# Attention 0 of a two-layer block: four softmax steps of 512 columns for eight of 256, exponentials in place in PSUM, three projection banks, and the output's low part on VectorE

**Profiler page.** One profiled execution on the slowest core, in us unless ns is written; L12 is line 12 of the kernel. 1 busy time (PEld: TensorE's weight loads), 2 busy tenths in 40 slices (PEclk: granted clock), 3 DMA queues, 4 the chain that ended last, 5 costly groups with the idle time before them and its releaser, 6 DMA issues. The chain is left out here.

```text
span 2250.1 us, 50818 instructions
## 1 busy us (share of the span) xinstructions
PE 1798.0 (80%) x13270; PEld 1271.3 (57%) x13271; DVE 1525.4 (68%) x3299; ACT 1199.1 (53%) x3675; POOL 1346.0 (60%) x1788
## 2 busy tenths in 40 slices
PE   0499999999999999999925899999827777777399
PEld 0266666666666666666614455555515565565276
DVE  9478778777877787787658344444438888887533
ACT  5377777777777777777763222222214444444133
POOL 5587788778777877887654111111138888887000
PEclk9999999999999999999965999999969999999599
DMA  4200000000000000000042111111131111110011
GB/s 137 95 16 26 24 15 26 26 20 19 26 26 13 26 26 25 13 26 26 10 154 73 42 50 49 49 51 49 45 68 38 43 41 37 44 40 24 7 37 37
DMA packets 107204, 89.82 MB, mean 40 GB/s; under 512 B 50464, under 2 KB 97568, under 8 KB 107168
## 3 DMA queue, kind: packets, MB, share of 16 engines
q1 hardware_dynamic: 100640, 71.54, 11.0%
q0 software_dynamic: 6528, 17.83, 2.9%
HBM read 67.31 MB, written 22.02 MB: 40 GB/s over the span
## 5 line engine op out<-in xcount | busy, mean ns | idle before, releaser
L841 ACT ACTIVATE E<-score,nb,rqT 128x128 f32<-128x128 f32 x512 | 231.1, 460 | 94.1 <-DVE nb L699 90.0
L1141 POOL DMA_INDIRECT e_rows<-y,e_now x72 | 68.3, 948 | 344.5 <-DVE e_now L1275 344.2
L707 DVE TENSOR_TENSOR E<-E,er 128x256 f32<-128x256 f32 x256 | 188.0, 734 | 8.8
L394 POOL TENSOR_TENSOR q<-q 128x512 f32<-128x512 f32 x128 | 174.0, 1360 | 23.2 <-DVE q L676 23.2
L412 POOL TENSOR_TENSOR attnT_lo<-attn,attnT_hi 128x256 f16<-128x256 f32 x256 | 174.7, 693 | 11.5 <-ACT attn L860 11.5
L563 PE MATMUL outp<-PT,v 128*128 128x256 f32 x512 | 160.1, 394 | 8.4 <-ACT PT L850 4.8
L692 DVE TENSOR_REDUCE mx<-score 128x2 f32<-128x256 f32 x256 | 106.3, 415 | 84.6 <-PE score L542 84.6
L550 PE MATMUL turnB<-ident,E 128*128 128x128 f32 x512 | 106.9, 291 | 70.8 <-DVE E L707 70.8
L542 PE MATMUL score<-kT,qT 128*128 128x128 f32 x1024 | 159.9, 279 | 0.0
L1254 ACT ACTIVATE e_iThi<-e_turn_i 128x512 f16<-128x512 f32 x72 | 43.0, 597 | 217.9 <-PE e_turn_i L1199 217.9
L1284 DVE TENSOR_TENSOR e_iTlo<-e_turn_i,e_iThi 128x512 f16<-128x512 f32 x72 | 49.8, 692 | 158.8 <-ACT e_iThi L1254 158.8
(11 more groups left out here) (319 smaller groups left out, 6245.3 us busy)
## 6 DMA issues: line engine op xcount, KB each, us to landing
sorted<-e_result SPq DMA_DIRECT2D x72, 128.0 KB, 1.7
split_b_stage<-in_e_w SPq DMA_DIRECT2D x16, 512.0 KB, 4.2
a_ctx<-in_ctxT SPq DMA_DIRECT2D x64, 128.0 KB, 2.4
raw<-rope_tables SPq DMA_DIRECT2D x192, 32.0 KB, 2.0
rope_tables<-table SPq DMA_DIRECT2D x4, 1024.0 KB, 6.0
xt<-in_x SPq DMA_DIRECT2D x32, 128.0 KB, 2.2
ctx<-in_ctxT SPq DMA_DIRECT2D x32, 128.0 KB, 2.1
xres<-in_x SPq DMA_DIRECT2D x32, 128.0 KB, 2.1
```

Of the source, the lines that this page charges most:

```text
L394: pool.tensor_tensor(q1[:, part], q1[:, part], q2[:, part], ALU.add).then_inc(po_add, 1)
L707: dve.tensor_tensor(E[:, u % 2, :, :], E[:, u % 2, :, :], er[:, u % 2, :].unsqueeze(2).broadcast_to([P, 2, P]), ALU.mult).then_inc(dv_norm, 1)
L841: i = act.activation(E[:, u % 2, m, :], score[u % 2][:, m * P:(m + 1) * P], ACT.Exp, bias=nb[:, u % 2, m:m + 1], scale=rqT[:, b, 2 * g + m ...
```

**Old kernel.**

- median of 3 runs: 2252.16 us
- profiled execution, span: 2250.1 us
- busy: TensorE / VectorE / ScalarE / GpSimd: 1798.0 / 1525.4 / 1199.1 / 1346.0 us
- from 300 to 900 us, inside attention 0: TensorE / VectorE / ScalarE / GpSimd: 556.28 / 465.12 / 444.63 / 483.27 us
- granted clock of TensorE from 300 to 900 us: 1.00

**Task.**

```python
x = x + tanh(g_xattn[0]) * L0_xattn(layernorm(x), ctx_2048, ...)
# L0_xattn: 16 query heads, 4 key/value heads, head size 128
q = rope(rms_norm(draft @ Wq.T))                    # 64 x 16 x 128 per sequence
kv_in = concat([context, draft])                    # 128 keys per sequence
k = rope(rms_norm(kv_in @ Wk.T)); v = kv_in @ Wv.T  # 128 x 4 x 128, each used by 4 query heads
probs = softmax(q @ k.T / sqrt(128))
return (probs @ v) @ Wo.T
```

**Modification.** The softmax of a tile goes in four steps `w` of four blocks (512 columns, a full PSUM bank). The exponentials are written over the scores in PSUM, and VectorE's normalisation reads them there and writes SBUF, so a score bank is free only after it. The turned probabilities have one bank for two; the projections have three for two. ScalarE's fp32 copy of the output (`attn32`) and GpSimd's `low_out` are gone: VectorE subtracts the high part from `outp` in PSUM in four operations of 512 columns, and `outp` is free for the next step only after that. The orders of issue of all four engines are written out anew. The counts of the semaphores follow (hunks of those alone are left out here).

```diff
@@ -173,7 +173,9 @@
     USES = ("k0", "k1", "q0", "q1", "q2", "tk0", "q3", "tq0", "v0", "tq1", "v1", "tk1", "tq2", "tq3")
     USE = {name: n + 1 for n, name in enumerate(USES)}
-    BANK = dict(k0=0, k1=1, q0=0, q1=1, q2=0, q3=1, v0=0, v1=1, tq2=0, tq3=1, tk0=2, tq0=2, tq1=2, tk1=2)
+    BANK = dict(k0=0, k1=1, q0=2, q1=0, q2=1, q3=2, v0=0, v1=1, tq2=2, tq3=0, tk0=3, tq0=3, tq1=3, tk1=3)
+    STEPS = 4
+    PAIRS = 4
     TURN = {name: n + 1 for n, name in enumerate(u for u in USES if u[0] == "t")}
     ROPED = ("k0", "k1", "q0", "q1", "q2", "q3")
         v = sb("v0", [P, NB, KV0 * HD0])
-        E = sb("E0", [P, 2, 2, P])
-        PT = sb("PT0", [P, 2, 2, P])
-        mx = sb("mx0", [P, 2, 2])
-        nb = sb("nb0", [P, 2, 2])
-        es = sb("es0", [P, 2, 2])
-        er = sb("er0", [P, 2, 2])
-        attn32 = sb("attn32_0", [P, 4, GROUP, S])
+        E = sb("E0", [P, 2, PAIRS, P])
+        PT = sb("PT0", [P, 2, PAIRS, P])
+        mx = sb("mx0", [P, 2, PAIRS])
+        nb = sb("nb0", [P, 2, PAIRS])
+        es = sb("es0", [P, 2, PAIRS])
...
@@ -230,11 +231,11 @@
         eps_q = sb("eps_q", [P, H0])
         eps_ln = sb("eps_ln0", [P, 1])
-        proj = [ps("proj0"), ps("proj1")]
+        proj = [ps("proj0"), ps("proj1"), ps("proj2")]
         turnA = ps("turnA")
         bank = proj + [turnA]
         score = [ps("score0"), ps("score1")]
-        turnB = [ps("turnB0"), ps("turnB1")]
+        turnB = ps("turnB")
         outp = ps("outp0")
...
@@ -430,18 +423,15 @@
                     part_a2(t)
                 if c is not None:
                     part_c(c)
...
+                if t is not None:
+                    finish_k(t, 0)
+                    finish_k(t, 1)
+                    add_q(t, 0)
+                    add_q(t, 1)
+                    add_q(t, 2)
+                    rms_q(t, 0)
+                    add_q(t, 3)
+                    rms_q(t, 1)
             iteration(0, None, None)
...
@@ -484,6 +474,8 @@
                     pe.wait_ge(dv_xlo, this(1, t, 1))
                     if c is not None:
                         pe.wait_ge(dv_gate, this(1, c, 1))
+                elif n == 0 and before[0] == "v":
+                    pe.wait_ge(ac_v, last(2, t, int(before[1]) + 1))
                 elif n == 0:
                     pe.wait_ge(ac_turn, last(6, t, TURN[before]))
                 elif before in ROPED:
@@ -530,43 +522,44 @@
                                       r[:, j, :], start=True, stop=True)
                 i.then_inc(pe_rq, 1)
-            def scores(p, u):
-                b, g = divmod(u, KV0)
-                if u < 4:
-                    pe.wait_ge(ac_turn, this(6, p, TURN[f"tq{g}"]))
-                pe.wait_ge(ac_exp, this(8, p, u - 1) if u >= 2 else last(8, p, 7 + u))
-                for m in range(2):
-                    h = GROUP * g + 2 * m
-                    i = pe.matmul(score[u % 2][:, m * P:(m + 1) * P], qT[:, b, h:h + 2, :], kT[:, b, g, :],
+            def scores(p, w):
+                b = w // 2
+                if w < 2:
+                    pe.wait_ge(ac_turn, this(6, p, TURN["tq1" if w == 0 else "tq3"]))
+                pe.wait_ge(dv_norm, this(8, p, 2 * w - 2) if w >= 2 else last(8, p, 2 * w + 6))
+                for m in range(PAIRS):
+                    h = 2 * PAIRS * (w % 2) + 2 * m
+                    i = pe.matmul(score[w % 2][:, m * P:(m + 1) * P], qT[:, b, h:h + 2, :], kT[:, b, h // GROUP, :],
                                   start=True, stop=True)
                 i.then_inc(pe_score, 1)
-            def turn_P(p, u):
-                pe.wait_ge(dv_norm, this(16, p, 2 * u + 2))
-                pe.wait_ge(ac_PT, this(8, p, u - 1) if u >= 2 else last(8, p, 7 + u))
-                for m in range(2):
-                    i = pe.transpose(turnB[u % 2][:, m * P:(m + 1) * P], E[:, u % 2, m, :], ident[:, :])
+            def turn_P(p, w):
+                pe.wait_ge(dv_norm, this(8, p, 2 * w + 2))
+                pe.wait_ge(ac_PT, this(4, p, w) if w >= 1 else last(4, p, 4))
+                for m in range(PAIRS):
+                    i = pe.transpose(turnB[:, m * P:(m + 1) * P], E[:, w % 2, m, :], ident[:, :])
                 i.then_inc(pe_PT, 1)
-            def weigh_v(p, u, c):
-                b, g = divmod(u, KV0)
-                pe.wait_ge(ac_PT, this(8, p, u + 1))
-                if u == 0:
+            def weigh_v(p, w, c):
+                b = w // 2
+                pe.wait_ge(ac_PT, this(4, p, w + 1))
+                if w == 0:
                     if c is not None:
                         pe.wait_ge(dv_x1, this(1, c, 1))
                     pe.wait_ge(ac_v, this(2, p, 2))
                 else:
-                    pe.wait_ge(ac_out, this(8, p, u))
-                pe.matmul(outp[:, 0:256], v[:, b, g * HD0:(g + 1) * HD0], PT[:, u % 2, :, :], start=True,
-                          stop=True).then_inc(pe_out, 1)
+                    pe.wait_ge(dv_lo, this(4, p, w))
+                for k in range(2):
+                    g = 2 * (w % 2) + k
+                    i = pe.matmul(outp[:, k * 256:(k + 1) * 256], v[:, b, g * HD0:(g + 1) * HD0],
+                                  PT[:, w % 2, 2 * k:2 * k + 2, :], start=True, stop=True)
+                i.then_inc(pe_out, 1)
             def out_projection(p, heads):
-                pe.wait_ge(ac_out, this(8, p, 8))
-                pe.wait_ge(po_lo, this(8, p, 6 if heads[-1] < 2 * GROUP else 8))
+                pe.wait_ge(dv_lo, this(4, p, 4))
                 for h in heads:
                     for a, b in ((0, 0), (0, 1), (1, 0)):
@@ -598,23 +591,51 @@
                     x_turn(t)
                 if c is not None:
                     out_projection(c, range(H0 // 2, H0))
...
+                if p is not None:
+                    turn_P(p, 0)
+                    scores(p, 2)
+                if t is not None:
+                    project(t, "k0")
+                if p is not None:
+                    weigh_v(p, 0, c)
+                if t is not None:
+                    project(t, "k1")
+                if c is not None:
+                    y_turn(c, t)
+                if p is not None:
+                    turn_P(p, 1)
+                    scores(p, 3)
+                if t is not None:
+                    project(t, "q0")
+                if p is not None:
+                    weigh_v(p, 1, c)
+                if t is not None:
+                    project(t, "q1")
+                if c is not None:
+                    route(c)
+                if p is not None:
+                    turn_P(p, 2)
+                if t is not None:
+                    project(t, "q2")
+                    turn(t, "tk0", c)
+                if p is not None:
+                    weigh_v(p, 2, c)
+                if t is not None:
+                    project(t, "q3")
+                    turn(t, "tq0", c)
+                if p is not None:
+                    turn_P(p, 3)
+                if t is not None:
+                    project(t, "v0")
+                    turn(t, "tq1", c)
+                if p is not None:
+                    weigh_v(p, 3, c)
+                if t is not None:
+                    project(t, "v1")
+                    turn(t, "tk1", c)
                 if t is not None:
                     turn(t, "tq2")
@@ -686,29 +707,38 @@
                                   sq[:, 2 * n - 2:2 * n, :].rearrange("p n (h d) -> p (n h) d", h=4), AX_X,
                                   ALU.add).then_inc(dv_ss, 1)
-            def maximum(p, u):
-                b, g = divmod(u, KV0)
-                dve.wait_ge(pe_score, this(8, p, u + 1))
-                dve.tensor_reduce(mx[:, u % 2, :], score[u % 2][:, 0:256].rearrange("p (m k) -> p m k", m=2), AX_X,
+            def maximum(p, w):
+                dve.wait_ge(pe_score, this(4, p, w + 1))
+                dve.tensor_reduce(mx[:, w % 2, :], score[w % 2][:, :].rearrange("p (m k) -> p m k", m=PAIRS), AX_X,
                                   ALU.max).then_inc(dv_max, 1)
-                dve.wait_ge(dv_max, this(16, p, 2 * u + 1))
-                if u == 0:
+                dve.wait_ge(dv_max, this(8, p, 2 * w + 1))
+                if w == 0:
                     dve.wait_ge(ac_rq, this(1, p, 1))
-                dve.wait_ge(ac_exp, this(8, p, u - 1) if u >= 2 else last(8, p, 7 + u))
-                dve.scalar_tensor_tensor(out=nb[:, u % 2, :], in0=mx[:, u % 2, :], scalar=-1.0,
-                                         in1=rqT[:, b, 2 * g:2 * g + 2], op0=ALU.mult,
+                dve.wait_ge(ac_exp, this(4, p, w - 1) if w >= 2 else last(4, p, 3 + w))
+                first = PAIRS * (w % 2)
+                dve.scalar_tensor_tensor(out=nb[:, w % 2, :], in0=mx[:, w % 2, :], scalar=-1.0,
+                                         in1=rqT[:, w // 2, first:first + PAIRS], op0=ALU.mult,
                                          op1=ALU.mult).then_inc(dv_max, 1)
-            def normalize(p, u):
```

(180 more changed lines are left out.)

**Estimate beforehand.** TensorE was taken to set the pace of attention 0, at 32.27 us per tile. New waits of 3.4 us replacing 2.3 to 3.5 us give +0.2 us per tile, 6 us over 31 tiles: 2258 us, range 2212 to 2305.

**Effect.** Slower: a run takes 1.3% more time than it did.

The changed kernel takes 2282.18 us (median of 4 runs, 2279.76 to 2285.4) where the kernel before takes 2252.18 us beside it: 1.0133 times as long, 95% interval 1.0119 to 1.0147. It is 30 us slower. The profiled execution took 2285.4 us, its span is 2283.0 us.

What follows compares the result with a forecast made beforehand.

Steps and rivals of the forecast that it cites:

- TensorE sets the pace: In attention 0 TensorE sets the 32.27 us per tile, waiting only about 2.3 us at matmuls and 3.5 us at weight loads.
- what is taken from the other engines: Per tile, eight 693 ns low parts leave GpSimd and eight 396 ns fp32 copies leave ScalarE, both off the path.
- the old waits: TensorE's waits for normalised E, 2.3 to 3.5 us per tile; if nothing replaced them, 31 tiles would give back 70 to 107 us.
- two new waits: TensorE waits about 1.4 us at the router and 2 us before move_rq at the tile's end, 3.4 us per tile together.
- the prediction's way to the other side: If engine slack hides the router and rq waits, a tile takes 31.3 us, the kernel 2222 us; chance of faster 0.38.
- The sum: Per tile, 3.4 us of new waits replace 2.3 to 3.5 us of old ones: +0.2 us, 6 us over 31 tiles.
- the side forecast: Whether the whole kernel gets faster or slower: chance of slower 0.52, faster 0.38, within 0.2% 0.10.
- The order that the prediction followed: Engines' orders of issue traced with measured durations from the output projection's start; a tile's last scores end at about 32.5 us.

**Why the prediction was right, and what it left out.**

**That TensorE sets the pace, and what is taken from the other engines gives nothing.** Right. GpSimd was given 186 us less to do, ScalarE 86 us and VectorE 74 us, and the kernel became slower. With the two operations below moved ahead, TensorE is busy for 97% of the stage.

**That the old waits for the normalised probabilities go.** Right. They came about five times in a tile, at most 0.6 us each, and took some 2.3 us at the matmuls; the changed kernel shows none of them. With both orders mended, a tile takes 29.57 us on average against 32.27 us before, 2.7 us less, with 0.6 us of other waits left. The forecast bound for the old waits was 2.3 to 3.5 us.

**That two new waits come, and where.** Right, from following the orders with measured durations. One was forecast at the router at 1.4 us, as ScalarE issues the copy of the turned layernorm behind four exponentials and another copy; it measured 1.6 us. The other was forecast at 2 us before the transposes of rq, the factors of the norm of q, as VectorE's last sum of squares stands behind a low part that waits for ScalarE; it measured 1.4 us, and 1.9 us once the router wait was gone. Together that is 3.07 us against 3.4 us forecast; the prediction's way to the other side, that slack in the engines hides them, did not come. Moving the layernorm's copy ahead took the kernel from 2282.2 to 2225.8 us, moving the sum of squares ahead took it to 2219.9 us, and both took it to 2163.9 us, 3.8% faster than the kernel before. So the loss does not belong to the wide steps, the exponentials in PSUM or the low part on VectorE as such: all three are still there in the kernel of 2163.9 us. The Trainium skill, page "PSUM — Partial Sum Buffer", section "Engine vs sequencer instructions", says that the queues of ScalarE, VectorE and GpSimd are strict first-in, first-out. The trace agrees: the copy of the turned layernorm started at 620.32 us, behind 1.8 us of exponentials and a copy of 0.6 us, although TensorE had begun to turn its input at 613.91 us.

**The term that was missing: the clock.** The sum had the new waits and the old ones nearly equal, +0.2 us per tile and 6 us in all, with 2258 us as the likeliest time. Measured were +0.97 us per tile and 30 us. The prediction counted a wait as its own length. In 24 of 30 tiles the granted clock then fell to 0.50 (1.2 GHz) for about 3.4 us behind the router wait, and projection matmuls of 512 columns started 0.43 us apart instead of 0.216 us. Such a tile takes 33.80 us and one without a fall 32.13 us: 1.67 us, and 40 us in all. The old waits, more of them but at most 0.6 us each at the matmuls, had left the clock at 1.00. With the router wait filled by seven matmuls whose result nobody reads, and the orders otherwise as in the changed kernel, the clock stayed at 1.00 in every tile but the last and the kernel took 2240.9 us, 0.4% less than the kernel before. With the same two places in the orders, but without the fall of the clock, the change would thus have made the kernel about 9 us faster, not slower.

**Luck in the side forecast.** The order that the prediction followed ended a tile at 32.5 us, 0.2 us above the 32.27 us that it read for the kernel before. The same 0.2 us is 3.4 us of new waits less 3.2 us of old ones, a value picked from within 2.3 to 3.5 us. But 32.27 us is a mean that has two short distances at the end in it (32.07 and 25.75 us); in every tile up to there the kernel before takes 32.50 us. Against that figure the followed order gives nothing at all, and without the clock the measured tile is 32.12 us, 0.38 us less. So the sum's +0.2 us had the wrong sign for what it contained, and "slower" came true through the clock, which it did not contain. The range held because it was wide enough for a term of 40 us.

**The main cause, outright.** The changed kernel is 30 us slower because the granted clock falls behind the new wait of 1.6 us before the router's matmuls, which costs 40 us. Without the falls the change is no loss: the two new waits of 1.6 and 1.4 us are there, the old ones are gone, and a tile takes 32.12 us against 32.50 us. Both the waits and the falls hang on the place of two operations: with both moved the kernel is 118 us faster, 67 us of it by shorter waits, 40 us by the clock in 24 tiles, and 6 us in the last tile.

**What stays open.** The same wait of 1.6 us at the router brought the clock down in 24 of 30 tiles of the changed kernel, but in only 6 of 30 when the rq wait was gone. With the router wait gone and the rq wait at 1.9 us it fell ten times; with the router wait filled and the rq wait at 1.4 us it did not fall in those 30 tiles. So either wait can bring it down, and the two together do it far more often. What spares one tile after each four or five was not tried. Nor was it tried which part of the change (four steps, the third projection bank, or the low part off GpSimd) takes away the old waits.

**What to carry to other kernels.**

When an order of issue is written anew around bigger steps, look for the small operation that another engine waits for and that now stands behind a big one: a 0.4 us copy behind 1.8 us of exponentials, a 1.2 us sum behind a low part that waits for its input. Moving two such operations turned 1.3% slower into 3.8% faster here, so a slower result says nothing about the form until the new waits have been read. Where TensorE sets the pace, price a new wait by the granted clock of the stretch behind it as well as by its own length. Five waits of up to 0.6 us left the clock alone here, and one of 1.6 us did not.

**What the runs showed of the hardware.**

- A wait of 1.6 us on TensorE, which had been busy before it and was busy after it, was followed by about 3.4 us at a granted clock of 0.50 instead of 1.00 in 24 of 30 tiles. These tiles also have a wait of 1.4 us in another place. The cost, 1.67 us (33.80 against 32.13 us), is as large as the wait. TensorE was still busy for 90% of such a tile (30.04 of 33.24 us).
- In the kernel before, TensorE waited at its matmuls about five times in a tile, 0.6 us at most and 2.3 us in all, and its clock stayed at 1.00 in the first 30 stretches of a tile's length.
- Seven matmuls whose result nobody reads, put into the wait, did not delay the router's matmuls (2.02 us behind the projection with and without them), and the kernel took 41 us less. They are a probe for the clock's share; taking both waits away is better by another 77 us (2163.9 against 2240.9 us).
- The exponential of 128 columns that writes over its input in PSUM took 427 ns on average from 300 to 900 us in the changed kernel, against 461 ns on average when it wrote to SBUF in the kernel before. The two kernels differ in more than the target, and no run isolates it.
